# Two graph-attention layers on one core: the middle 118 steps of a four-deep software pipeline written out instead of looped

## Chip, core and metric

The kernel runs on one core of a Trainium2 chip. The metric is the device time of one launch in microseconds (us). The kernel before takes 2706.5 us, the median of 3 runs (2705.55 to 2706.93).

## What is computed

The input is a batch of 128 graphs with 128 nodes each and 512 features per node, and for each graph a 128x128 matrix of edges. Every graph is independent of the others. Two residual layers with a layer norm follow each other:

```python
# layer 0: two graph-attention layers inside
mask = (adj > 0) | eye
h = elu(gat_layer(x, mask, W1, a_src1, a_dst1, b1, concat=True))      # 4 heads of 256
h = gat_layer(h, mask, W2, a_src2, a_dst2, b2, concat=False)          # 1 head of 512
x = layernorm(x + h)
# layer 1
Wh = x @ W                                                            # 512 x 512
e = where(adj > 0, leaky(Wh @ a1 + (Wh @ a2).T), -9e15)
x = layernorm(x + leaky(softmax(e, axis=1) @ Wh))
```

A `gat_layer` multiplies by its weight, forms a score for every pair of nodes from two vectors, masks it, takes the softmax over the source nodes, and multiplies the attention by the projected features. So each graph passes three products with a weight (512x1032, 1024x516, 512x516 with the attention columns appended), three softmaxes of 128x128 (four of them side by side in the first) and three products of attention and features.

## The kernel before, in words

**Numbers.** Every matrix product is made of three products in a reduced type: an operand is split into a high part (ScalarE rounds a copy) and a low part (operand minus high part, on VectorE or GpSimd), and high*high, high*low and low*high are added up in PSUM. So for almost every matrix there is a pair `..._hi` and `..._lo`. `xl_hi` and `xl_lo` are the two parts of `xl`, the projected features of the first attention layer (128x1024).

**Pipeline.** The work of graph g is spread over steps g to g+4. In step i the engines work on graph i (first projection `xw1`, first softmax, `av1`), graph i-1 (ELU, second projection `hw2`, second attention), graph i-2 (first layer norm, transposes `x1t`, third projection `xw3`), graph i-3 (third attention) and graph i-4 (second layer norm and output). There are 132 steps, 0 to 131, for 128 graphs. Steps 4 to 126 have nearly the same work; only the first and last few lack some of it.

**Order.** Nothing is scheduled by a planner. Each of the five engines has its own `step(i, c)`, a list of calls written out by hand; an engine executes its list strictly in order, and the engines are bound to each other by semaphore waits alone. A wait is on a count that grows with the graph number (`g * per + ...`). `c` is i mod 2 and picks one of two buffers. SyncE issues all DMAs; GpSimd issues none.

**Loop.** `run(eng, step)` is what all five engines call. For steps 0 to 5 and 124 to 131 it calls `step` with i as a Python number: each wait then has a constant, each DMA a constant address. For steps 6 to 123 it opens a loop on the engine with two steps per pass (59 passes); there i is a register, and the instruction stream of each engine also holds instructions that work out the values of waits and the addresses in registers, and one set of count, compare and branch per pass. The loop has no barrier between engines. `live(g)` is true for every register value.

**Lines that the change and the prediction touch.** On VectorE the stretch of `step` that matters is `att_xl(i)`, `bias_xl(i)` (writes `xl`, line 826), `masked_scores` (four instructions, line 677), `p3_rest` (line 784), `normalise2(i - 2, c)` (writes `x1`, line 771, 128x512), `leaky` (693), `negative_max` (687), `make_mask_t(i + 1)` (writes `mask_t`, line 699). On ScalarE `xl_halves(i)` waits for `xl` and writes `xl_hi` (line 564). On GpSimd `xl_rest(i)` waits for `xl_hi` and writes `xl_lo` (line 961). On TensorE `x1t(i - 2)` waits for `x1` and transposes it (line 443); it stands in the middle of `hw2(i - 1)`, between its parts 4 and 5, so all later products queue behind it.

```python
# GpSimd, in xl_rest(g)
wait(pool, xl_hi_s, g)
wait(pool, av1_s, g - 1, 2)
pool.tensor_tensor(xl_lo[:, :], xl[:, 0:HF], xl_hi[:, :], ALU.subtract).then_inc(xl_lo_s, 1)
# VectorE, in normalise2(g, c)
wait(dve, rstd2_s, g)
wait(dve, x1_relu3_s, g - 2)
dve.tensor_scalar(x1[:, c, :], y2[:, :], ln2[:, 6:7], ln2[:, 13:14],
                  ALU.subtract, ALU.mult).then_inc(x1_s, 1)
# TensorE, in x1t(g, c)
wait(pe, x1_s, g)
```

Of the kernel before, what the change touches and what calls it, by code (L numbers as in the profile page):

```python
# [36 lines left out]
def resnorm_gat_kernel(nc, x, x_t, adj_t, w1, a_src1, a_dst1, b1, w2, a_src2, a_dst2, b2, w3, a3, out):  # L37
    B, N, D = x.shape
# [10 lines left out]

    LOOP_FROM, LOOP_TO, STEPS = 6, B - 4, B + 4

    with ExitStack() as ctx:
        def sb(name, shape, dt=F32):
# [113 lines left out]

        def run(eng, step):  # L170

            for i in range(LOOP_FROM):
                step(i, i % 2)
            with eng.Fori(LOOP_FROM, LOOP_TO, 2) as i:
                step(i, 0)
                step(i + 1, 1)
            for i in range(LOOP_TO, STEPS):
                step(i, i % 2)

        a1_rows = (h, ex)
        a2_rows, a3_rows = res, x1
# [34 lines left out]
        def _(sp):  # L219
# [54 lines left out]
            for u in (*PARTS2, PARTS3[0]):  # L274
                load_part(u)
            run(sp, step)
            for c in range(2):
                sp.wait_ge(res_out[c], 16 * (B // 2))

        @block.tensor  # L280
        def _(pe):
# [175 lines left out]
            def step(i, c):  # L457
# [19 lines left out]
                av2(i - 1)  # L477

            run(pe, step)

        @block.scalar
        def _(act):
# [166 lines left out]
            weight_hi(PARTS2)  # L649
            weight_hi(PARTS3[:1])  # L650
            run(act, step)

        @block.vector
# [387 lines left out]
```

## Time and profile before

| what | value |
|---|---|
| median of the runs | 2706.5 us (2705.55 to 2706.93) |
| profiled execution, first to last instruction (its span) | 2703.5 us |
| median of the runs less that span | 3.0 us |
| TensorE matmul busy | 2573.6 us, 95% of the span |
| VectorE busy | 2403.2 us, 89% |
| ScalarE busy | 1507.9 us, 56% |
| GpSimd busy | 1452.4 us, 54% |
| DMA | 117.57 MB, mean 43 GB/s |
| mean granted TensorE clock | 0.989 of full speed |

The profile is of one execution. It calls TensorE PE (and its weight loads PEld), VectorE DVE, ScalarE ACT, GpSimd POOL and SyncE SP; an engine's sequencer is PEldq, DVEq, ACTq, POOLq, SPq, and instructions that only touch registers, branches or semaphores belong to it and are not counted as busy. The only time that the profile has of its own execution is the span; what lies around it in a run is taken as the 3.0 us of the table. Tile names appear without buffer numbers: `x<-y,ln` on line 771 is the `x1` of `normalise2`, and `p_n`, `xl_lo`, `mask_t` are as in the code.

### The profile page before, as it was taken

Reading aid. Unit: us, or ns where it says so; the run is one execution under the profiler, and the core shown is the slowest. Engines: PE = TensorE matmul, PEld = TensorE weight load, DVE = VectorE, ACT = ScalarE, POOL = GpSimd, SP = SyncE. Lnnn points to the kernel's source line nnn. Section 1 sums busy time; section 2 is a strip of 40 time slices with the busy share of each in tenths; the row PEclk is TensorE's granted clock in tenths of the full one; section 3 lists DMA queues with packets and bytes.
Section 4 is the critical chain, followed back from the end, with each engine's and each line's share of the span. In section 5 each row is a group of like instructions: output and inputs, shape, how many; then the busy total and the mean of one; then the engine's idle time right before and its main releaser. Section 6 shows DMA issues by size and latency. Waiting matters only on the chain.

```text
span 2703.5 us, 62887 instructions
## 1 busy us (share of the span) xinstructions
PE 2573.6 (95%) x19072; PEld 2495.7 (92%) x19072; DVE 2403.2 (89%) x5876; ACT 1507.9 (56%) x3982; POOL 1452.4 (54%) x1045
## 2 busy tenths in 40 slices
PE   3999999999999999999999999999999999999996
PEld 3899999999999999999999999999999999999985
DVE  7789989989998998998998998998998999899885
ACT  2455555555555555555555555555555555555553
POOL 5455555555555555555555555555555555555542
PEclk8999999999999999999999999999999999999997
DMA  4011111111111111111111111111111111111100
GB/s 155 31 39 38 50 39 38 46 43 38 43 45 38 39 49 38 39 49 38 38 50 38 38 50 38 38 50 38 38 49 39 38 44 44 38 43 46 38 31 20
DMA packets 76975, 117.57 MB, mean 43 GB/s; under 512 B 8465, under 2 KB 24849, under 8 KB 76945
## 3 DMA queue, kind: packets, MB, share of 16 engines
q1 hardware_dynamic: 76944, 117.21, 13.0%
q8 instruction: 14, 0.23, 0.0%
q14 instruction: 17, 0.13, 0.0%
HBM read 83.62 MB, written 33.55 MB: 43 GB/s over the span
## 4 chain that ended last, share of the span: by engine, by line
PE 56%; DVE 22%; issue 18%; POOL 2%; DVEq 1%; ACT 1%; DMA 0%; POOLq 0%; SPq 0%
PE pair L289 27%; PE wide L289 13%; DVE h L722 5%; DVE ln L736 4%; PE heads L426 3%; DVE ht_lo L799 3%; PE heads L402 2%; PE score L359 2%; PE score L384 2%; PE wide L443 2%; DVE z L677 2%; PE pair L426 2%; DVE nmax L687 1%; DVE ln L742 1%; PE heads L407 1%
## 5 line engine op out<-in xcount | busy, mean ns | idle before, releaser
L961 POOL TENSOR_TENSOR xl_lo<-xl,xl_hi 128x1024 fp32r<-128x1024 f32 x128 | 420.7, 3286 | 608.9 <-ACT xl_hi L564 608.9
L289 PE MATMUL pair<-w_hi,ht_hi 128*128 128x258 f32 x2048 | 445.7, 299 | 48.2 <-DVE ht_lo L799 40.4
L289 PE MATMUL pair<-w_hi,ht_lo 128*128 128x258 f32 x2048 | 413.5, 283 | 0.0
L289 PE MATMUL pair<-w_lo,ht_hi 128*128 128x258 f32 x2048 | 413.0, 283 | 0.0
L973 POOL TENSOR_TENSOR wh_lo<-wh,wh_hi 128x516 fp32r<-128x516 f32 x128 | 166.5, 1301 | 450.9 <-ACT wh_hi L511 450.9
L289 PEld LDWEIGHTS pair<-w_hi,ht_hi 128*128 128x128 f32 x2048 | 324.0, 190 | 90.4 <-issue 79.4
L289 PE MATMUL wide<-w_hi,xt_hi 128*128 128x344 f32 x1536 | 350.2, 337 | 27.4 <-ACT w_hi L490 27.4
L693 DVE SCALAR_TENSOR_TENSOR e<-z 128x128 f32<-128x128 f32 (+1 forms) x384 | 371.0, 966 | 4.5
L289 PE MATMUL wide<-w_hi,xt_lo 128*128 128x344 f32 x1536 | 327.0, 321 | 0.0
L289 PE MATMUL wide<-w_lo,xt_hi 128*128 128x344 f32 x1536 | 325.5, 320 | 0.0
L289 PEld LDWEIGHTS pair<-w_lo,ht_hi 128*128 128x128 f32 x2048 | 318.8, 190 | 0.0
L289 PEld LDWEIGHTS pair<-w_hi,ht_lo 128*128 128x128 f32 x2048 | 317.7, 190 | 0.0
L289 PEld LDWEIGHTS wide<-w_hi,xt_hi 128*128 128x128 f32 x1536 | 253.3, 190 | 41.0 <-issue 27.3
L289 PEld LDWEIGHTS wide<-w_hi,xt_lo 128*128 128x128 f32 x1536 | 259.6, 188 | 0.0
L289 PEld LDWEIGHTS wide<-w_lo,xt_hi 128*128 128x128 f32 x1536 | 259.1, 189 | 0.0
L289 PE MATMUL wide<-w_hi,x_hi 128*128 128x258 f32 x1024 | 228.4, 304 | 0.2 <-DVE x_lo L791 0.2
L529 ACT ACTIVATE x_hi<-wide 128x512 fp32r<-128x512 f32 x128 | 76.6, 599 | 251.1 <-PE wide L443 251.1
L699 DVE TENSOR_SCALAR mask_t<-adj 128x128 bf16<-128x128 int32 x128 | 207.9, 1624 | 0.0
L289 PE MATMUL wide<-w_lo,x_hi 128*128 128x258 f32 x1024 | 206.6, 283 | 0.0
L289 PE MATMUL wide<-w_hi,x_lo 128*128 128x258 f32 x1024 | 206.4, 283 | 0.0
L985 POOL TENSOR_TENSOR p_n<-p,rden 128x512 f32<-128x512 f32 x128 | 133.2, 1041 | 131.9 <-DVE rden L778 131.9
L573 ACT ACTIVATE p<-e,nmax 128x128 f32<-128x128 f32 x512 | 198.4, 393 | 3.7 <-DVE nmax L687 3.3
(123 smaller groups left out, 6695.8 us busy)
## 6 DMA issues: line engine op xcount, KB each, us to landing
xt<-in_x_t SPq DMA_DIRECT2D x128, 256.0 KB, 2.7
x_in<-in_x SPq DMA_DIRECT2D x128, 256.0 KB, 2.6
out<-res SPq DMA_DIRECT2D x128, 256.0 KB, 2.1
adj<-in_adj_t SPq DMA_DIRECT2D x128, 64.0 KB, 1.7
w_raw<-in_w SPq DMA_DIRECT2D x9, 512.0 KB, 3.7
h<-in_a_src SPq DMA_DIRECT2D x1, 512.0 KB, 4.6
ex<-in_a_dst SPq DMA_DIRECT2D x1, 512.0 KB, 6.4
xl<-in_w SPq DMA_DIRECT2D x1, 512.0 KB, 8.9
```

What stands on the lines that cost most here:

```text
L289: mm = pe.matmul(d, lhs[a], rhs[b](ch), start=(k == 0 and n == 0), stop=(k == kts - 1 and n == 2), skip_group_check=True)
L426: mm = pe.matmul(dst, a[:, :], b[:, 0:D], start=(n == 0), stop=(n == 2))
L529: act.activation(x1_hi[:, :], wide[:, 2, :], ACT.Copy).then_inc(x1_hi_s, 1)
L573: act.activation(p1[:, k, :], e1[:, k * N:(k + 1) * N], ACT.Exp, bias=nmax1[:, k:k + 1], accum_out=den1[:, k:k + 1]).then_inc(p1_s, 1)
L693: dve.scalar_tensor_tensor(out=e, in0=z, scalar=SLOPE, in1=z, op0=ALU.mult, op1=ALU.max).then_inc(e_s, 1)
L699: dve.tensor_scalar(dst, adj[:, c, :], 0.0, MASKED, ALU.is_le, ALU.mult).then_inc(done, 1)
L722: dve.scalar_tensor_tensor(out=h[:, cols], in0=ex[:, cols], scalar=1.0, in1=heads[:, b, :], op0=ALU.min, op1=ALU.max).then_inc(h_s, 1)
L736: dve.bn_stats(ln[:, 0:6], y[:, :]).then_inc(bn_s, 1)
L799: dve.scalar_tensor_tensor(out=ht_lo[:, cols], in0=heads[:, half, :], scalar=-1.0, in1=ht_hi[:, cols], op0=ALU.add, op1=ALU.subtract).then ...
L961: pool.tensor_tensor(xl_lo[:, :], xl[:, 0:HF], xl_hi[:, :], ALU.subtract).then_inc(xl_lo_s, 1)
L973: pool.tensor_tensor(wh_lo[:, :], wh[:, :], wh_hi[:, :], ALU.subtract).then_inc(wh_lo_s, 1)
L985: pool.tensor_tensor(p1_n[:, :, :], p1[:, :, :], rden1[:, :].unsqueeze(2).broadcast_to([P, H, N]), ALU.mult).then_inc(p1_n_s, 1)
```

## The change

`run` no longer opens a loop. It calls `step(i, i % 2)` with i as a Python number for all 132 steps, on every engine. So the 118 steps 6 to 123 get the same form that steps 0 to 5 and 124 to 131 have had: constants in waits and DMA addresses, no register arithmetic, no branch. The order of calls within a step, the buffers, the waits and what they wait for stay as they are. The instruction stream of each engine in memory becomes longer, 132 written steps instead of 14 written ones and a body of two.

```diff
-    LOOP_FROM, LOOP_TO, STEPS = 6, B - 4, B + 4
+    STEPS = B + 4
...
         def run(eng, step):
 
-            for i in range(LOOP_FROM):
+            for i in range(STEPS):
                 step(i, i % 2)
-            with eng.Fori(LOOP_FROM, LOOP_TO, 2) as i:
-                step(i, 0)
-                step(i + 1, 1)
-            for i in range(LOOP_TO, STEPS):
-                step(i, i % 2)
```

## Rows read from the trace of the kernel before

**Rows 1.** The page: span, busy time of each engine, granted clock in slices.

```profile
span 2703.5 us, 62887 instructions
PE 2573.6 (95%) x19072; PEld 2495.7 (92%) x19072; DVE 2403.2 (89%) x5876; ACT 1507.9 (56%) x3982; POOL 1452.4 (54%) x1045
PEclk8999999999999999999999999999999999999997
```

**Rows 2.** Stretches between transposes of `p_n` (PE, line 384): length, busy times, clock.

```profile
161.08:2563.52 2402.44, 2357.73 (x17584) 2290.73 (x17583) 2174.84 (x5311) 1377.12 (x3659) 1321.07 (x945) 1.00 0.13 42
117.42:161.08 43.66, 40.47 (x300) 38.81 (x299) 38.02 (x91) 23.72 (x63) 20.45 (x17) 1.00 0.12 41
2563.52:2629.07 65.55, 60.74 (x450) 58.34 (x448) 57.03 (x136) 35.54 (x94) 30.54 (x25) 1.00 0.10 32
1016.12:1036.71 20.59, 19.98 (x151) 19.41 (x150) 18.64 (x46) 11.74 (x32) 11.19 (x9) 1.00 0.13 41
1036.71:1056.84 20.13, 19.99 (x152) 19.42 (x151) 18.22 (x46) 11.60 (x32) 11.20 (x9) 1.00 0.13 42
```

**Rows 3.** Waits (total, times, longest) in 2563.52 to 2629.07, written out.

```profile
PE wide L443 <- DVE x L771: 4.3, 3, 1.4
PE pair L289 <- DVE ht_lo L799: 0.4, 2, 0.2
```

**Rows 4.** Line 771: duration min/median/max in 2564 to 2640, in 180 to 2560.

```profile
L771 DVE TENSOR_SCALAR x<-y,ln x3: 2606/2607/2611, 2577.8 to 2621.5; 128x512 f32<-128x512 f32 x3
L771 DVE TENSOR_SCALAR x<-y,ln x117: 531/539/544, 195.7 to 2557.6; 128x512 f32<-128x512 f32 x117
```

**Rows 5.** Timeline of a written-out step: start, duration, instruction, [idle before <- releaser].

```profile
2619.05 1.22 DVE L826 TENSOR_TENSOR xl<-wide,b_rows 128x1032 f32<-128x1032 f32 x1
2620.30 1.06 ACT L564 ACTIVATE xl_hi<-xl 128x1024 fp32r<-128x1024 f32 x1 [0.80 <-DVE xl L826]
2621.45 2.36 POOL L961 TENSOR_TENSOR xl_lo<-xl,xl_hi 128x1024 fp32r<-128x1024 f32 x1 [4.71 <-ACT xl_hi L564]
2621.49 2.61 DVE L771 TENSOR_SCALAR x<-y,ln 128x512 f32<-128x512 f32 x1
2624.15 0.66 PE L443 MATMUL wide<-ident,x 128*128 128x128 f32 x4 [1.42 <-DVE x L771]
2625.33 0.22 DVE L699 TENSOR_SCALAR mask_t<-adj 128x128 bf16<-128x128 int32 x1
```

**Rows 6.** Timeline of the same stretch of a looped step.

```profile
1007.74 1.22 DVE L826 TENSOR_TENSOR xl<-wide,b_rows 128x1032 f32<-128x1032 f32 x1
1008.99 1.06 ACT L564 ACTIVATE xl_hi<-xl 128x1024 fp32r<-128x1024 f32 x1 [0.80 <-DVE xl L826]
1010.17 0.54 DVE L771 TENSOR_SCALAR x<-y,ln 128x512 f32<-128x512 f32 x1
1010.22 3.35 POOL L961 TENSOR_TENSOR xl_lo<-xl,xl_hi 128x1024 fp32r<-128x1024 f32 x1 [4.79 <-ACT xl_hi L564]
1011.27 0.60 PE L443 MATMUL wide<-ident,x 128*128 128x128 f32 x4
1011.95 1.70 DVE L699 TENSOR_SCALAR mask_t<-adj 128x128 bf16<-128x128 int32 x1
```

**Rows 7.** POOL's sequencer on line 163 (the waits): 1009 to 1011, then 2621 to 2622.

```profile
L163 POOLq FUSED_REGOPS  x1: 37/37/37, 1010.1 to 1010.1; - x1
L163 POOLq EVENT_SEMAPHORE  x1: 17/17/17, 1010.2 to 1010.2; - x1
...
L163 POOLq EVENT_SEMAPHORE  x1: 17/17/17, 2621.4 to 2621.4; - x1
```

**Rows 8.** Waits in all looped periods, 181.5 to 2563.5.

```profile
PE pair L289 <- DVE ht_lo L799: 36.7, 64, 0.6
```

**Rows 9.** Timeline of an early written-out step (step 2).

```profile
90.38 0.54 DVE L771 TENSOR_SCALAR x<-y,ln 128x512 f32<-128x512 f32 x1
90.61 3.17 POOL L961 TENSOR_TENSOR xl_lo<-xl,xl_hi 128x1024 fp32r<-128x1024 f32 x1 [6.28 <-ACT xl_hi L564]
```

**Rows 10.** DMA queues (packets, MB, share of 16 engines): 85 to 200, then 200 to 2560.

```profile
q8 instruction: 7, 0.11, 0.5%
q14 instruction: 8, 0.07, 0.2%
...
q1 hardware_dynamic: 66816, 98.86, 12.6%
```

## The prediction

> **What bounds the kernel now.** I read the page first. The span is 2703.5 us and PE is busy for 95% of it, DVE for 89% [rows 1], so PE's order of work sets the pace, and what counts is each hole in PE's row. The second view was busy time by stretches, cut where PE transposes `p_n`, which happens once a step. From 161.08 to 2563.52 lie 118 steps that run in the loop: 2402.44 us, so 2402.44 / 118 = 20.360 us a step [rows 2]. The kernel has a few full steps that are written out already, just ahead of the loop and just behind it, and they have the very form that the change gives to the 118. Two of them take 43.66 us, the three behind the loop 65.55 us [rows 2]: 109.21 / 5 = 21.842 us a step. The written-out steps are the slower ones, by 1.482 us each, at the same granted clock of 1.00. The rest of the reading was to find out why, and whether it would hold for 118 steps in a row.
>
> Third, the waits of the written-out steps behind the loop. PE waits at the transposes of `x1` for DVE's line 771, 4.3 us in three steps, 1.4 us in each [rows 3]. In the looped steps that wait doesn't occur. Fourth, line 771 by itself: 2606 to 2611 ns in each written-out step, 531 to 544 ns in 117 looped ones [rows 4]. It is the same 128x512 instruction on the same data layout.
>
> Fifth, the timelines. In the written-out step GpSimd's `xl_lo` starts at 2621.45, DVE's `x1` at 2621.49, and `x1` ends at 2624.10, 0.29 us after `xl_lo` ends at 2623.81 [rows 5]. In the looped step `x1` starts at 1010.17 and `xl_lo` at 1010.22; now `x1` takes 0.54 us, and it is `mask_t`, a DVE instruction of the same kind that starts at 1011.95, which lasts 1.70 us and ends at 1013.65, 0.08 us after `xl_lo` ends at 1013.57 [rows 6]. Where it is not in the way of `xl_lo`, `mask_t` takes 0.22 us [rows 5]. So whichever of the two DVE instructions starts while `xl_lo` is running is held until it has ended. In the loop `x1` slips in 0.05 us ahead and the victim is `mask_t`, for which PE does not wait; written out, `x1` comes 0.04 us too late and PE stands behind it.
>
> The Trainium skill has this as a rule (SBUF — State Buffer, section "SBUF: two separate sides"): VectorE in its two-port modes and GpSimd share a pair of ports by an exclusive lock, and whoever starts first keeps it for the whole instruction. By that rule `x1` would end its full 0.54 us behind `xl_lo`, at 2624.35; the row has 2624.10, and the row's time is the one used.
>
> **The change, part by part.** (1) *GpSimd's register work goes.* In the loop its sequencer executes a register instruction of 37 ns between the end of `xl_hi` and the semaphore wait of 17 ns before `xl_lo`; written out there is the semaphore instruction alone [rows 7]. From the end of `xl_hi` to the start of `xl_lo` is 1010.22 - 1010.05 = 0.17 us in the loop and 2621.45 - 2621.36 = 0.09 us written out [rows 5, 6]: GpSimd starts 0.08 us earlier. (2) *DVE's own path to `x1` stays.* From the start of `xl` (line 826) to the start of `x1` are 1010.17 - 1007.74 = 2.43 us in the loop and 2621.49 - 2619.05 = 2.44 us written out [rows 5, 6], since DVE's instructions stand back to back there and its register work is done while they run. ScalarE's `xl_hi` starts 1.25 us after `xl` in both and lasts 1.06. So all three distances are fixed by the same event, the start of `xl`, and the order of `x1` and `xl_lo` is decided anew in every step and the same way in each: `x1` first by 0.05 us becomes `xl_lo` first by 0.04 us.
>
> (3) *What the turned order costs.* PE finds `x1` missing and stands for 1.42 us [rows 5]; after it the matmuls don't overlap with earlier ones, and PE's busy time is (40.47 + 60.74) / 5 = 20.24 us a step instead of 19.98 [rows 2]. That is 1.42 + 0.26 = 1.68 us against the shorter kind of looped step, of 20.13 us. What DVE gets back on `mask_t`, 1.70 - 0.22 = 1.48 us [rows 5, 6], buys nothing: PE is already late, and DVE's next instructions wait for what comes after the transposes.
>
> (4) *What the removed register work gives.* The looped steps alternate between 20.59 and 20.13 us [rows 2]. In the longer one PE waits 0.6 us for `ht_lo` (36.7 us in 64 of them) [rows 8]; in written-out steps that wait is at most 0.2 us [rows 3]. So (20.59 - 20.13) / 2 = 0.23 us a step is the most I can credit to the loop's arithmetic and branches.
>
> (5) *Constants in DMA addresses and waits of SP.* I cost them at nothing. DMAs take 13% of the engines' time [rows 2], loads are two buffers deep, and PE waits for none in any of the stretches. Should SP be quicker, its loads still wait for the release of a buffer. From both sides: a gain or loss has to show in the written-out steps too, and it is then inside the 21.842.
>
> (6) *A longer instruction stream.* The trace has instruction packets from 85 to 200 us, 7 of 0.11 MB in all on one queue and 8 on another, and from 200 to 2560 us, in the loop, only the data queue is listed [rows 10]. The written-out steps run while such packets arrive and show no other hole of PE's than those named, so I cost the stream at nothing beyond the 21.842. Its upper bound is below with the rivals.
>
> **The sum.** From the terms: +1.68 - 0.23 = +1.45 us a step. From whole steps: 21.842 - 20.360 = +1.482 us. They agree to 0.03; I take the second, as it holds everything at once. 118 x 1.482 = +174.9 us. The span becomes 2703.5 + 174.9 = 2878.4. The median of the runs stands 3.0 us above the profiled span, so the predicted time is 2881 us, 6.5% slower.
>
> **Rivals.** (A) *The order is not turned* (the other side). It takes one place, the start of `xl_lo` against `x1`, and it decides at 0.04 us. If `xl_lo` comes later by that much, the written-out steps are looped ones without the 0.23 us: 118 x (20.13 - 20.36) = -27 us, 2679 us. For it: 0.04 us is little, a profile may shift an engine by as much, and one early written-out step has the good order, `x1` at 90.38 with 0.54 us and `xl_lo` at 90.61 [rows 9]. Against it: there ScalarE was late (GpSimd waited 6.28 us for `xl_hi` instead of 4.7), and all later written-out steps turned. Also the median of the unprofiled runs fits the span to 3.0 us, so the loop's order at least is the same with and without a profile. The Trainium skill (Runtime: NRT & Kernel Launch, section "Instruction fetch mechanics") says that branches break the sequential prefetch of instructions and that kernels therefore prefer full unrolling; by that rule this change gains, at most the 27 us of this rival. The loop's own rows with 0.23 us a step leave room for no more.
>
> (B) *The instruction stream holds up PE.* The 7 packets of one queue take 0.5% of 16 engines in 115 us, 9.2 us, so 1.3 us each, and there are 7 in 115 / 21.8 = 5.3 steps. If each held PE for its whole time, it would be 1.7 us a step more, 118 x 1.7 = 205 us, 3086 us. Against it: the written-out steps in the trace fetch at this rate and have PE's 1.42 us and 0.2 us and no third hole. For it: only five or so such steps in a row were ever seen.
>
> (C) *The order is turned only sometimes*, by jitter. With every second step turned, half of the 118 cost 21.84 and half 20.13: 118 x (20.985 - 20.36) = +74 us, 2780 us. Against it: line 771 varies by 13 ns over 117 looped steps and by 5 ns over three written-out ones [rows 4], less than the 40 ns that decide.
>
> (D) *The slow steps are a transient* at the edges of the loop and a long run settles back to about the looped pace: 2706 us. Against it: the two ahead of the loop have 21.83 on average and the three behind it 21.85 [rows 2], with no trend, after opposite histories.
>
> **How the numbers follow.** Forecast 0.87, A 0.05, B 0.03, C 0.03, D 0.02. The time is that of the forecast, 2881. Its own range: the two groups of written-out steps differ by 0.02 us, 2 us over 118; I allow 8 steps to escape the turned order (8 x 1.71 = 14 us) and 0.15 us a step for what a long stream may add (18 us), and round to 2864 and 2900. That leaves out the 0.13 of the rivals and a few in a hundred more, so it is also the range for 8 in 10. About 0.2% (5 us) is what a measurement of this kernel can tell from no change. Faster by more than that: A, 0.05. Within: D, 0.02. Slower: the forecast, B and C, 0.93.
>
> **What the changed kernel's profile would show.** Right: line 771 at about 2610 ns in some 125 of 128 instances; `mask_t` at about 216 ns; a wait of PE at line 443 for DVE `x` of 125 x 1.4 = 175 us in total; GpSimd's `xl_lo` at 2.36 us; PE's wait for `ht_lo` at 0.2 us in each step; 21.84 us between transposes of `p_n` from step 3 on; no register instructions; instruction packets in every slice; the clock still at 1.00. Wrong in step (2) or (3): line 771 still at 539 ns. Wrong in (6): a hole of PE's that the waits put down to issue, as often as instruction packets come. A time under 2700 would mean A, one above 2910 B.

## The result, and the profile after

The written-out kernel takes 2878.6 us (median of 4 runs, 2877.87 to 2880.78) against 2706.0 us before (2705.23 to 2706.93). The ratio is 1.0639, with a 95% interval of 1.0624 to 1.0654: 6.4% slower, 2.4 us under the 2881 us forecast and inside the range.

The page of the changed kernel, as in [rows 1]. Line numbers are eight lower than before below `run`: 763 is the old 771, 435 the old 443, 953 the old 961.

```profile
span 2879.0 us, 59161 instructions
PE 2608.9 (91%) x19072; PEld 2500.5 (87%) x19072; DVE 2470.3 (86%) x5876; ACT 1531.2 (53%) x3982; POOL 1337.1 (46%) x1045
PEclk8999999999999999999999999999999999999998
```

PE has the same 19072 matmuls, is busy 35 us longer and has lost four points of share: 140 us more of idle time. The clock is as before, so it is no part of this. There are 3726 instructions fewer in the trace, and no step has a register instruction any more.

The same 118 steps as the first of [rows 2] (length, then busy times of PE, PEld, DVE, ACT, POOL, clock, DMA share, GB/s):

```profile
162.64:2739.16 2576.52, 2392.61 (x17585) 2295.18 (x17583) 2241.51 (x5311) 1400.33 (x3659) 1205.63 (x945) 1.00 0.12 40
```

2576.52 / 118 = 21.835 us a step where it was 20.360, and 2576.52 - 2402.44 = 174.1 us of the span's 2879.0 - 2703.5 = 175.5 us lie here. 34.9 us of them are PE's longer busy time (2392.61 - 2357.73); most of the rest is in the waits of PE in this stretch (total, times, longest):

```profile
PE wide L435 <- DVE x L763: 166.8, 118, 1.4
PE pair L281 <- DVE ht_lo L791: 1.0, 6, 0.2
```

The first answers to [rows 3]: in every one of the 118 steps PE stands 1.4 us at the transposes of `x1`. The second answers to [rows 8], where it was 36.7 us: this wait is gone. The instructions concerned, from 180 to 2760 us (duration min/median/max), answer to [rows 4]:

```profile
L763 DVE TENSOR_SCALAR x<-y,ln x118: 2595/2604/2610, 198.7 to 2753.4; 128x512 f32<-128x512 f32 x118
L953 POOL TENSOR_TENSOR xl_lo<-xl,xl_hi x118: 2357/2363/2370, 198.7 to 2753.4; 128x1024 fp32r<-128x1024 f32 x118
```

Not one `x1` escaped. The timeline of a step in the middle, as in [rows 5]:

```profile
1005.56 1.07 ACT L556 ACTIVATE xl_hi<-xl 128x1024 fp32r<-128x1024 f32 x1 [0.80 <-DVE xl L818]
1006.70 2.36 POOL L953 TENSOR_TENSOR xl_lo<-xl,xl_hi 128x1024 fp32r<-128x1024 f32 x1 [4.71 <-ACT xl_hi L556]
1006.74 2.60 DVE L763 TENSOR_SCALAR x<-y,ln 128x512 f32<-128x512 f32 x1
1009.27 0.68 DVE L685 SCALAR_TENSOR_TENSOR e<-z 128x512 f32<-128x512 f32 x1
1009.40 0.66 PE L435 MATMUL wide<-ident,x 128*128 128x128 f32 x4 [1.43 <-DVE x L763]
1010.58 0.22 DVE L691 TENSOR_SCALAR mask_t<-adj 128x128 bf16<-128x128 int32 x1
```

`xl_lo` starts 0.07 us after the end of `xl_hi` and 0.04 us ahead of `x1`. DVE's instruction ends at 1009.34, 0.28 us after `xl_lo` (1009.06). `mask_t`, the victim in the loop, is down to 0.22 us.

The instruction packets, of which the loop had none, from 200 to 2740 us:

```profile
q8 instruction: 142, 2.33, 0.4%
q14 instruction: 136, 1.11, 0.1%
```

### The profile page after: what moved, and what is told of

It is laid out like the page before. It is cut to its first block, busy times and chain, and to the rows that moved or that the text cites. A ratio compares the mean times of both kernels' runs of the same rounds, so it can differ in the third digit from the quotient of the medians.

```text
span 2879.0 us, 59161 instructions
## 1 busy us (share of the span) xinstructions
PE 2608.9 (91%) x19072; PEld 2500.5 (87%) x19072; DVE 2470.3 (86%) x5876; ACT 1531.2 (53%) x3982; POOL 1337.1 (46%) x1045
## 3 DMA queue, kind: packets, MB, share of 16 engines
q8 instruction: 156, 2.56, 0.4%
q14 instruction: 149, 1.22, 0.1%
## 4 chain that ended last, share of the span: by engine, by line
issue 60%; POOL 36%; DVE 2%; POOLq 1%; PE 0%; DMA 0%; SPq 0%; ACT 0%; DVEq 0%
POOL xl_lo L953 10%; POOL x_lo L971 6%; POOL x_b L933 6%; POOL xt_lo L959 6%; POOL x_relu L940 4%; POOL wh_lo L965 2%; POOL mask L947 2%; POOL p_n L977 1%; POOLq L163 0%; DVE relu L657 0%; DVE y L657 0%; DVE x_relu L657 0%; DMA ex<-in_a_dst 0%; PE wide L281 0%; DVE mask_t L691 0%
## 5 line engine op out<-in xcount | busy, mean ns | idle before, releaser
L953 POOL TENSOR_TENSOR xl_lo<-xl,xl_hi 128x1024 fp32r<-128x1024 f32 x128 | 304.4, 2378 | 598.7 <-ACT xl_hi L556 598.7
L281 PE MATMUL pair<-w_hi,ht_hi 128*128 128x258 f32 x2048 | 446.0, 299 | 20.5 <-DVE ht_lo L791 3.7
L685 DVE SCALAR_TENSOR_TENSOR e<-z 128x128 f32<-128x128 f32 (+1 forms) x384 | 381.2, 993 | 4.5
L763 DVE TENSOR_SCALAR x<-y,ln 128x512 f32<-128x512 f32 x128 | 327.3, 2557 | 0.0
L435 PE MATMUL wide<-ident,x 128*128 128x128 f32 x512 | 84.4, 288 | 182.2 <-DVE x L763 182.2
L435 PEld LDWEIGHTS wide<-ident,x 128*128 128x128 f32 x512 | 54.1, 141 | 208.6 <-DVE x L763 208.6
```

The costliest lines, as they stand in the source:

```text
L281: mm = pe.matmul(d, lhs[a], rhs[b](ch), start=(k == 0 and n == 0), stop=(k == kts - 1 and n == 2), skip_group_check=True)
L435: mm = pe.transpose(wide[:, 2, k * P:(k + 1) * P], x1[:, c, k * P:(k + 1) * P], ident[:, :])
L685: dve.scalar_tensor_tensor(out=e, in0=z, scalar=SLOPE, in1=z, op0=ALU.mult, op1=ALU.max).then_inc(e_s, 1)
```

## The experiments

The theory: the loss is the turned order of `xl_lo` and `x1` on a resource that DVE and GpSimd share, and it hangs on some hundredths of a microsecond in GpSimd's start. The main rival: a written-out program costs time as such, by its stream of instructions. Each ratio is against runs of the kernel before on the same chip: 2705.7 us for the first two experiments, the looped kernel with swapped waits and the written-out one with the wait for `x1`; 2705.3 for the written-out one with swapped waits and for VectorE's list alone; 2704.9 for the other four.

### One engine at a time

In the first two, `run` got an argument that says for each engine whether the 118 steps are written out or looped.

```diff
-            run(pool, step)
+            run(pool, step, written_out=True)     # the other four engines loop
```

> Only GpSimd's list is written out for steps 6 to 123; the other four engines keep the loop. Theory (GpSimd's register instruction ahead of xl_lo decides the order of xl_lo and x1): the full loss comes with this engine alone, x1 (L771) 2.6 us in the looped steps, PE waits 1.4 us at the transposes of x1, 21.8 to 22.1 us a step, 2875 to 2905 us. Rival (the written-out form of the whole program costs time, by its instruction stream or otherwise): GpSimd's list is about a fiftieth of all instructions, so 2706 us and x1 at 0.54 us.

2900.8 us, ratio 1.0723 (1.0705 to 1.0741). The second is the reverse, four engines written out and GpSimd looped:

> TensorE, VectorE, ScalarE and SyncE are written out for steps 6 to 123, GpSimd alone keeps the loop. Theory: GpSimd's register instruction is there, so x1 keeps its 0.54 us in those steps and nothing is lost; with the other engines' register work gone the step is between 20.13 and 20.36 us, 2679 to 2706 us. Rival (instruction stream): 98% of the added stream is here, so nearly the whole loss, 2850 to 2880 us, whatever x1 takes.

2681.2 us, ratio 0.9909 (0.9893 to 0.9926). Line 775 here is `x1`, in the 118 steps of each, the first kernel's row first:

```profile
L775 DVE TENSOR_SCALAR x<-y,ln x118: 2599/2606/2618, 176.2 to 2753.3; 128x512 f32<-128x512 f32 x118
```

```profile
L775 DVE TENSOR_SCALAR x<-y,ln x118: 528/534/540, 175.2 to 2535.4; 128x512 f32<-128x512 f32 x118
```

So the loss comes with GpSimd's list alone, and with the other four lists the same edit is a gain of 24.5 us. The first kernel is even worse than the changed one (22.03 us a step, 2598.98 / 118), which fits that it pays for the turned order and keeps the loop's cost on the other engines. The rival falls here: nearly all of the added stream is in the fast kernel.

### Only the order of two waits

`xl_rest` waits for `xl_hi` and for the product that last read `xl_lo` (`av1` of the graph before, long done). The waits were exchanged, first in the looped kernel before, then in the written-out one, and nothing else:

```diff
-                    wait(pool, xl_hi_s, g)
                     wait(pool, av1_s, g - 1, 2)
+                    wait(pool, xl_hi_s, g)
```

> The kernel before, loop and all, with the two waits ahead of xl_lo in the other order: first the product before (long done), then xl_hi, so that the register instruction between them is done before xl_hi arrives. Theory: xl_lo starts about 0.08 us earlier, ahead of x1, and the looped kernel gets the whole loss, x1 at 2.6 us, 2875 to 2905 us. Rival (loop or no loop is what matters): 2706 us.

2801.2 us, ratio 1.0350 (1.0333 to 1.0367). Neither number of the expectation was met, and why is the best view of the mechanism. The two steps of the loop's body came out differently; two in a row on the timeline:

```profile
1001.46 1.07 ACT L564 ACTIVATE xl_hi<-xl 128x1024 fp32r<-128x1024 f32 x1 [0.80 <-DVE xl L826]
1002.65 0.53 DVE L771 TENSOR_SCALAR x<-y,ln 128x512 f32<-128x512 f32 x1
1002.67 3.36 POOL L961 TENSOR_TENSOR xl_lo<-xl,xl_hi 128x1024 fp32r<-128x1024 f32 x1 [4.77 <-ACT xl_hi L564]
...
1022.07 1.06 ACT L564 ACTIVATE xl_hi<-xl 128x1024 fp32r<-128x1024 f32 x1 [0.80 <-DVE xl L826]
1023.21 2.36 POOL L961 TENSOR_TENSOR xl_lo<-xl,xl_hi 128x1024 fp32r<-128x1024 f32 x1 [4.71 <-ACT xl_hi L564]
1023.25 2.60 DVE L771 TENSOR_SCALAR x<-y,ln 128x512 f32<-128x512 f32 x1
```

and PE's wait over the 118 steps (total, times, longest):

```profile
PE wide L443 <- DVE x L771: 83.5, 59, 1.4
```

In both, `x1` starts 0.12 us after the end of `xl_hi` (1002.65 - 1002.53 and 1023.25 - 1023.13). `xl_lo` starts 0.14 us after it in the first and 0.08 us in the second. The records of the waits tell the two apart: in the first, the wait for `xl_hi` is a semaphore instruction of its own ahead of `xl_lo`; in the second, `xl_lo` carries that wait itself. So 59 of the 118 steps are turned, and a looped kernel has half of the loss: 59 x 1.71 us (21.84 less 20.13) = 101 us were to be expected, and the 118 steps take 2503.63 - 2402.44 = 101.2 us longer. The whole kernel loses only 95.5 us, since at the edges the new order of waits frees three of the seven `x1` that were held before (4 instances are held there instead of 7). The loop as such is no protection.

> The changed kernel, all written out, with the two waits ahead of xl_lo in the other order and nothing else. In the looped kernel with this edit, the step whose wait for xl_hi came as a semaphore instruction of its own had xl_lo 0.14 us behind xl_hi and x1 (at 0.12 us) ahead of it; the step where xl_lo itself carried the wait had 0.08 us and lost. Theory: here the wait for xl_hi is the one of its own, xl_lo comes at 0.14 us, 0.02 us behind x1, x1 keeps 0.54 us in all steps, 20.13 us a step, 2665 to 2680 us. Rival (the order of waits makes no difference in written-out code, or 0.02 us is too little to hold in every step): 2880 us, or between, by the share of steps with x1 at 2.6 us.

2678.5 us, ratio 0.9903 (0.9886 to 0.9919): 200 us less than the changed kernel, by the order of two lines. A step of its timeline,

```profile
1000.40 1.06 ACT L556 ACTIVATE xl_hi<-xl 128x1024 fp32r<-128x1024 f32 x1 [0.80 <-DVE xl L818]
1001.58 0.54 DVE L763 TENSOR_SCALAR x<-y,ln 128x512 f32<-128x512 f32 x1
1001.61 3.36 POOL L953 TENSOR_TENSOR xl_lo<-xl,xl_hi 128x1024 fp32r<-128x1024 f32 x1 [4.77 <-ACT xl_hi L556]
```

and the wait of PE over the 118 steps:

```profile
PE wide L435 <- DVE x L763: 4.4, 3, 1.5
```

`xl_lo` comes 0.15 us behind `xl_hi` by these rows and 0.03 us behind `x1`. In 3 of the 118 steps `x1` was held all the same (6 of all 128). The recorded starts do not tell these steps from the others: `xl_lo` is 26 to 27 ns behind `x1` in the three and 16 to 29 ns behind it in the other 115. So why these three were turned stays open. No step of this kernel has a register instruction, yet the delay is there; what decides is whether `xl_lo` itself carries the wait for `xl_hi`.

### An order that doesn't hang on hundredths

```diff
                     wait(pool, xl_hi_s, g)
                     wait(pool, av1_s, g - 1, 2)
+                    wait(pool, x1_s, g - 2)
```

> The changed kernel with one more wait ahead of GpSimd's xl_lo, for x1 of this step, so that xl_lo starts behind x1. Theory: x1 0.54 us, PE's wait at L435 gone, xl_lo starts 0.4 us later than in the loop and still ends long before the product that needs it; the step is 20.13 us (the loop's shorter step) to 20.36 us, 2679 to 2706 us. Rival (instruction stream): PE's time stays lost in other places, over 2800 us.

2667.0 us, ratio 0.9858 (0.9841 to 0.9874), the fastest kernel of this case, 1.4% faster than the one before and 211.6 us faster than the changed one. Its 118 steps (columns as above), and then `x1` and `xl_lo` in a step of its timeline:

```profile
156.24:2531.90 2375.66, 2358.58 (x17585) 2291.22 (x17583) 2148.91 (x5311) 1369.53 (x3659) 1244.00 (x945) 1.00 0.13 44
```

```profile
1015.99 0.53 DVE L763 TENSOR_SCALAR x<-y,ln 128x512 f32<-128x512 f32 x1
1016.69 2.69 POOL L954 TENSOR_TENSOR xl_lo<-xl,xl_hi 128x1024 fp32r<-128x1024 f32 x1 [5.45 <-DVE x L763]
```

2375.66 / 118 = 20.133 us, the loop's shorter step. It reads as many instruction packets as the changed kernel (156 and 149 on the whole page of either), so the longer stream costs nothing that can be measured here. GpSimd starts `xl_lo` 0.7 us later than it could and nobody waits for it. The same wait in the looped kernel:

> The kernel before, loop and all, with the added wait for x1 ahead of GpSimd's xl_lo. Theory (order and loop are two separate costs): in the loop x1 was never held, so the looped steps stay at 20.36 us (20.59 and 20.13 in turn); only the seven written-out steps at the edges lose their 1.7 us, about -11 us, 2695 us. It then stands some 28 us above the written-out kernel with the same wait (2667), which is the price of the loop. Rival (it is xl_lo's earlier end, not the missing loop, that made that kernel fast): about 2667 us here too.

2695.0 us, ratio 0.9963 (0.9949 to 0.9978): the 10 us of the seven written-out steps at the edges that had `x1` held. Its 118 looped steps take 2402.99 us, unchanged. So with the order fixed on both sides, the loop costs 2695.0 - 2667.0 = 28 us (27.3 in the 118 steps, 2402.99 - 2375.66), and that is what writing it out brings where it turns nothing.

### How long is the DVE instruction held?

`xl_lo` as two GpSimd instructions of 512 columns each:

```diff
-pool.tensor_tensor(xl_lo[:, :], xl[:, 0:HF], xl_hi[:, :], ALU.subtract).then_inc(xl_lo_s, 1)
+pool.tensor_tensor(xl_lo[:, 0:512], xl[:, 0:512], xl_hi[:, 0:512], ALU.subtract)
+pool.tensor_tensor(xl_lo[:, 512:HF], xl[:, 512:HF], xl_hi[:, 512:HF],
+                   ALU.subtract).then_inc(xl_lo_s, 1)
```

> The changed kernel with xl_lo made by two GpSimd instructions of 128x512 instead of one of 128x1024. Theory (the DVE instruction is held until the one GpSimd instruction that was first has ended): the first half takes 1.2 us, x1 is held to its end and takes 1.5 us instead of 2.6, PE waits 0.3 us instead of 1.42, 20.5 to 20.7 us a step, 2710 to 2745 us. Rival (it is held as long as GpSimd has work of this kind queued): x1 2.6 us or more, 2880 us.

2829.5 us, ratio 1.0459 (1.0442 to 1.0477). A step of its timeline, and then waits over the 118 steps:

```profile
1009.19 1.28 POOL L953 TENSOR_TENSOR xl_lo<-xl,xl_hi 128x512 fp32r<-128x512 f32 x1 [4.71 <-ACT xl_hi L556]
1009.23 1.53 DVE L763 TENSOR_SCALAR x<-y,ln 128x512 f32<-128x512 f32 x1
1010.43 1.47 POOL L954 TENSOR_TENSOR xl_lo<-xl,xl_hi 128x512 fp32r<-128x512 f32 x1
1010.68 1.76 DVE L685 SCALAR_TENSOR_TENSOR e<-z 128x512 f32<-128x512 f32 x1
1010.82 0.44 PE L435 MATMUL wide<-ident,x 128*128 128x128 f32 x2 [0.34 <-DVE x L763]
```

```profile
DVE rden L770 <- ACT p L565: 122.3, 118, 1.1
PEld score L376 <- POOL p_n L979: 28.0, 119, 0.2
PEld wide L351 <- DVE att L825: 42.9, 118, 0.4
```

For `x1` the mechanism came out as expected: it takes 1.53 us, held to the end of the one GpSimd instruction ahead of it, and PE waits 0.34 us for it. The time did not: 2530.77 / 118 = 21.45 us a step instead of 20.5 to 20.7. Three quarters of PE's wait was taken away, yet less than a quarter of the step's loss of 1.70 us came back. The row of L685 shows what the expectation had left out. It is `leaky`, on DVE's way from `x1` to the first softmax, and it now meets the second half of `xl_lo` and is held in its turn: 1.76 us instead of 0.68 in the changed kernel. From the start of `x1` to DVE's reciprocal of the first softmax (L770) are 1014.93 - 1009.23 = 5.70 us here and 1012.44 - 1006.74 = 5.70 us in the changed kernel, against 1019.99 - 1015.99 = 4.00 us in the kernel with the wait for `x1`. So the split gave PE its `x1` 1.07 us sooner and the softmax nothing. The consumers of the softmax became the late ones: of the 1.3 us against 20.13, aligning the matmuls of a step with those of the kernel with the wait for `x1` puts 0.49 us at the transposes of `x1`, 0.32 us at the broadcast of the second attention's vector (L351), 0.18 us at the transposes of `p_n` (L376), and the rest in smaller shifts. In the changed kernel DVE waits as long in the softmax (120.0 us at L770), but PE's own 1.4 us at the transposes of `x1` hide it.

### DVE ahead by moving `x1`

```diff
+                normalise2(i - 2, c)
                 p3_rest(i - 3)
-                normalise2(i - 2, c)
```

> The changed kernel with normalise2 (x1) moved ahead of p3_rest in VectorE's list, so that x1 starts 0.26 us earlier and takes the port ahead of xl_lo, GpSimd's list untouched. Theory: x1 0.54 us, xl_lo 3.3 us as in the loop, no wait of PE at L435, 20.13 us a step, 2665 to 2680 us. Rival (the stall comes from the overlap with xl_lo in whatever order): still over 2800 us.

2688.2 us in the median, but the five runs lie between 2680.9 and 2725.2, where other kernels here spread by 1 to 5 us. The four without the longest have a ratio of 0.9926 (0.9910 to 0.9943). `x1` is at 0.53 us in all 118 steps. In two steps of the profiled run (2725.2 us), the first a short and the second a long one:

```profile
294.78 0.53 DVE L763 TENSOR_SCALAR x<-y,ln 128x512 f32<-128x512 f32 x1
295.00 3.43 POOL L953 TENSOR_TENSOR xl_lo<-xl,xl_hi 128x1024 fp32r<-128x1024 f32 x1 [4.71 <-ACT xl_hi L556]
295.23 0.33 DVE L776 SCALAR_TENSOR_TENSOR p_lo<-p,rden,p_hi 128x128 fp32r<-128x128 f32 x1
...
501.57 0.53 DVE L763 TENSOR_SCALAR x<-y,ln 128x512 f32<-128x512 f32 x1
501.78 2.56 POOL L953 TENSOR_TENSOR xl_lo<-xl,xl_hi 128x1024 fp32r<-128x1024 f32 x1 [4.71 <-ACT xl_hi L556]
502.02 2.47 DVE L776 SCALAR_TENSOR_TENSOR p_lo<-p,rden,p_hi 128x128 fp32r<-128x128 f32 x1
```

`p3_lo`, which now stands behind `x1`, has become a victim too, in 44 of its 128 instances: `xl_lo` and `p3_lo` both have their start while `x1` runs, and either may get in first. Their recorded starts behind that of `x1` vary by no more than 0.02 us and do not tell one case from the other. The distance between transposes is 20.13 us in calm stretches and 21.3 to 21.5 us in the others. The only trace is of the longest run, at a granted clock (0.991) like that of the other four (0.989 to 0.991); that these, 14 to 22 us above the 2667.0 us of the kernel with the wait for `x1`, had `p3_lo` held in fewer steps is likely but not shown. In this trace the loss is not tied to `x1`; it meets whichever DVE instruction of such a kind lies behind the start of `xl_lo`.

The Trainium skill (SBUF — State Buffer, section "SBUF: two separate sides") counts a VectorE instruction with two SBUF inputs, against a GpSimd instruction that reads SBUF, among those that take the shared ports. By that rule `p3_lo`, which reads `p3` and `p3_hi`, can be held, and the trace agrees for the steps in which `xl_lo` got in first, with 2.47 us beside 0.33.

### What the loop's 28 us are

The kernel before again, with one engine's list written out, once ScalarE's and once VectorE's:

```diff
-            run(act, step)
+            run(act, step, written_out=True)      # and in the other kernel run(dve, ...)
```

> Only ScalarE's list is written out for steps 6 to 123. Theory on the 0.23 us a step of the loop: in every second looped step ScalarE's branch back delays wh_hi by 0.3 us, GpSimd's wh_lo with it, and this then collides with small DVE instructions (L753 at 552 ns), ht_lo is late and PE waits 0.6 us. So with ScalarE alone written out the alternation of 20.59 and 20.13 us is gone: 20.13 to 20.2 us a step, 2679 to 2687 us. Rival (VectorE's own register work and branch delay ht_lo): 2706 us.

2681.4 us, ratio 0.9913 (0.9896 to 0.9929); the alternation is 20.13 and 20.20 us.

> Only VectorE's list is written out for steps 6 to 123. Theory (the loop's 0.23 us a step comes from ScalarE's branch alone): the alternation of 20.59 and 20.13 us stays, 2700 to 2706 us, x1 at 0.54 us. Rival (VectorE's register work has a share of its own): between 2681 and 2700 us.

2705.2 us, ratio 1.0001 (0.9991 to 1.0010); the alternation of 20.11 and 20.59 us stays. The place is seen on the timeline of a longer step of the kernel before:

```profile
1021.38 0.64 ACT L511 ACTIVATE wh_hi<-wh 128x516 fp32r<-128x516 f32 x1 [0.28 <-issue]
1022.18 1.30 POOL L973 TENSOR_TENSOR wh_lo<-wh,wh_hi 128x516 fp32r<-128x516 f32 x1 [3.77 <-ACT wh_hi L511]
1022.94 0.55 DVE L753 SCALAR_TENSOR_TENSOR ln<-ln 128x1 f32<-128x1 f32 x1
```

ScalarE comes back from its branch 0.28 us late; GpSimd's `wh_lo` is then late, and a DVE instruction on a single column takes 0.55 us and ends at 1023.49 with `wh_lo` (1023.48), where it takes 0.20 us otherwise. Of the 256 instances of this line 59 take over 0.4 us in the kernel before, 59 with VectorE's list written out, and one with ScalarE's. With ScalarE written out the line's longest in the 118 steps is 0.215 us, and PE's wait for `ht_lo` falls from 36.7 to 12.9 us. So 23.5 of the 28 us come through ScalarE's list, and there too a held DVE instruction lies between cause and cost. The rest goes with GpSimd's: with GpSimd alone looped the 118 steps take 2380.46 us, with nothing looped and the order kept 2375.66, which is 4.8 us less. That the collision with `wh_lo` is the link was read from the trace; no kernel moved `wh_lo` alone.

## Why the prediction was right, point by point

*The sum.* 21.842 us was forecast for a step, 21.835 measured; 174.9 us for all, and 174.1 measured in the same 118 steps. Taking whole written-out steps that were already in the trace, instead of adding up register instructions, made the number good.

*Step (1), GpSimd starts 0.08 us earlier.* The distance was right (77 ns instead of 163 to 165 by the two traces), its reason only half. I put it to the register instruction of [rows 7]. The swapped waits show 0.14 us in written-out code without any register instruction and 0.08 us in a looped step. What shortens the start is that `xl_lo` itself carries the wait for `xl_hi`. The semaphore instruction that I read as a wait of `xl_lo` is there in both forms and, by its semaphore in the records, belongs to GpSimd's next instruction. I had read an instruction's place on the timeline as its role.

*Step (2), DVE's path stays.* Right: `x1` starts 0.12 us behind the end of `xl_hi` in each of the kernels with DVE's list unchanged.

*Step (3), the cost of the turned order.* 1.68 us forecast; 21.835 - 20.133 = 1.70 us between two written-out kernels that differ in one wait, which fixes this order. PE's wait is 166.8 / 118 = 1.41 us of it, and its longer busy time (2392.61 - 2358.58) / 118 = 0.29 us.

*Step (4), what the loop's register work costs.* 0.23 us a step forecast, 28 / 118 = 0.24 measured. I put it to arithmetic and branches at large; 23.5 us of the 28 come with ScalarE's list, none with VectorE's alone, and most of the rest with GpSimd's. One sign that I gave was off: PE's wait for `ht_lo` was to be 0.2 us in each step and came in 6 of 118.

*Steps (5) and (6), addresses and the stream, at nothing.* Right: with 2.56 MB of instruction packets on one queue and 1.22 MB on the other, the written-out kernel with the order kept runs at the loop's shorter step.

*Rival A* was priced at 2679 us. Kernels in which the order holds measured 2678.5 (waits swapped, 6 of 128 instances of `x1` still held) and 2667.0 (wait for `x1`, none held, at the edges neither). It did not happen by itself in any of 118 steps. *Rival B* is shown false by the same kernels. *Rival C*, a mixture, did not occur in the changed kernel but is real close by: 59 of 118 steps in the looped kernel with swapped waits, 3 of 118 in the written-out one, and, with `p3_lo` for its victim, 44 of 128 instances in the traced run with `x1` moved. *Rival D* fell with the first steps after the old loop's start.

*The 3.0 us around the span.* This term was mis-read. In every run whose span is listed, whichever the kernel, the time stands 1.7 to 1.9 us above the span of the same execution (2880.78 - 2879.0 = 1.8 for the profiled one). The 3.0 us came from taking the span of one execution from the median of others, and so held 1.2 us of the scatter between executions. Against that the span came 0.6 us longer than forecast (2879.0 for 2878.4), though the 118 steps were 0.8 us shorter, as the edges grew by 1.4 us; and the profiled execution is the longest of four, 2.2 us above the median. That the forecast came within 2.4 us is luck to that extent: these errors are of the size of the scatter, and they cancel in part.

## What to carry to other kernels

Before pricing an edit that reaches all steps, look for steps of the old kernel that already have the new form; here five of them held the answer, and the popular reason for the edit pointed the other way. Where VectorE and GpSimd both work from SBUF, look at which instruction starts first, and if the one on the critical path wins by a few hundredths of a microsecond, make the order a wait: it cost nothing here and turned a loss of 6.4% into a gain of 1.4%. Cutting the instruction that holds the other engine in two may only pass the stall on: PE got its `x1` 1.07 us sooner, the second half held the next DVE instruction, and the softmax behind it was as late as before.

## What the runs showed of the hardware that I had not expected

- Where a wait is placed matters by hundredths: `xl_lo` starts 0.08 us after its releaser ends if it carries the wait itself, 0.14 us if the wait is a semaphore instruction of its own, 0.16 us if it rides on a register instruction ahead (0.17 by the rounded rows of the prediction).
- A margin of 0.02 to 0.03 us between the recorded starts of two engines held in 115 of 118 steps, one of 0.04 to 0.05 us in all. The three that failed had no smaller margin than the rest.
- A held instruction ends a little behind the one that held it, and not by its own whole length: `mask_t` 0.08 us (of 0.22), `p3_lo` 0.15 us (of 0.33), `x1` 0.28 us (of 0.54), `leaky` 0.54 us (of 0.68).
- In the good order GpSimd is the one that takes longer, 3.35 us instead of 2.36. In the looped step of [rows 6] DVE's `leaky` follows `x1` at 1010.63 for 0.68 us, and `xl_lo` ends 2.26 us behind it; in the kernel with the wait for `x1` it is 2.26 us again (1019.38 - 1017.12). That suggests that `xl_lo` is held through `leaky` too; no run tests it alone.
- Even a VectorE instruction on one column was held: 0.55 us instead of 0.20.
- A count, compare and branch on the engines is small (56 ns for DVE's compare and branch, 45 ns for ScalarE's), but the engine's next instruction came 0.28 us late, and by way of a collision PE lost 0.46 us in that step.
